# Cosine products of the rotary part read from the projection's PSUM banks in halves

**Profile.** How to read it: one execution, slowest core, us unless ns; L and a number is a source line. 1 busy time by engine, 2 the same in 40 slices (tenths; PEclk the granted TensorE clock), 3 DMA queues, 4 the chain that set the end, 5 groups by cost and what they waited for, 6 DMA issues and landing times. The chain is left out here.

```text
span 617.4 us, 6915 instructions; the slowest of 8 cores (612.2 to 617.4 us)
## 1 busy us (share of the span) xinstructions
PE 531.3 (86%) x2302; PEld 281.3 (46%) x2302; DVE 432.8 (70%) x814; ACT 277.5 (45%) x462; POOL 331.4 (54%) x158
## 2 busy tenths in 40 slices
PE   0846796878899989989989989999987997999985
PEld 0524453344445435445535445554444464444553
DVE  5666669547965965975894895764178667887575
ACT  2554543424444444445535444444443214888421
POOL 9300575745867797797797798887915000000000
PEclk9957899979999999999999999999999799999998
DMA  8174740461451262242243143000000000000000
GB/s 214 54 159 133 176 121 0 96 163 68 102 147 68 69 144 96 68 101 86 69 102 74 63 115 92 0 2 0 1 0 2 1 1 1 1 1 1 2 1 17
DMA packets 15957, 40.27 MB, mean 65 GB/s; under 512 B 3617, under 2 KB 6049, under 8 KB 15922
## 3 DMA queue, kind: packets, MB, share of 16 engines
q1 hardware_dynamic: 15922, 39.83, 25.2%
HBM read 6.20 MB, written 0.26 MB: 10 GB/s over the span
## 5 line engine op out<-in xcount | busy, mean ns | idle before, releaser
L598 POOL TENSOR_TENSOR prob_sum<-prob_sum,probs 128x1024 f32<-128x1024 f32 x92 | 239.7, 2605 | 56.4 <-ACT probs L672 49.4
L672 ACT ACTIVATE probs<-ps_s 128x512 f32<-128x512 f32 x256 | 143.9, 599 | 136.1 <-PE ps_s L852 131.6
L744 DVE TENSOR_REDUCE maxima<-ps_p 128x1 f32<-128x512 f32 x224 | 145.1, 682 | 83.7 <-PE ps_p L891 83.6
L860 PE MATMUL ps_o<-probs,v_tm 128*64 128x512 f32 x512 | 126.7, 616 | 0.0
L851 PE MATMUL ps_s<-q_hi_twice,k_hi_lo 128*128 128x512 f32 x256 | 109.9, 429 | 4.6 <-DMA q_lo_shift<-shift_fm 3.1
L891 PE MATMUL ps_p<-k_hi_lo,q_hi_twice 128*128 128x512 f32 x224 | 92.9, 433 | 24.1 <-DVE maxima L744 18.9
L852 PE MATMUL ps_s<-q_lo_shift,k_hi_one 128*128 128x512 f32 x256 | 102.7, 401 | 0.0
L891 PEld LDWEIGHTS ps_p<-k_hi_lo,q_hi_twice 128*128 128x128 f32 x224 | 42.6, 190 | 74.0 <-DVE maxima L744 35.2
L598 POOL TENSOR_TENSOR prob_sum<-probs 128x1024 f32<-128x1024 f32 x16 | 38.8, 2425 | 61.1 <-ACT probs L672 60.9
L1725 POOL TENSOR_TENSOR rest_fm<-h_fm_e,x_fm 128x256 f32<-128x256 f32 x2 | 1.4, 726 | 128.7 <-DVE h_fm_e L1754 128.7
L851 PEld LDWEIGHTS ps_s<-q_hi_twice,k_hi_lo 128*128 128x128 f32 x256 | 49.3, 192 | 38.4 <-issue 21.1
(11 more groups left out here) (274 smaller groups left out, 634.8 us busy)
## 6 DMA issues: line engine op xcount, KB each, us to landing
swapped<-rot SPq DMA_DIRECT2D x30, 256.0 KB, 2.4
q_hi_twice<-swapped SPq DMA_DIRECT2D x28, 256.0 KB, 4.4
k_hi_lo<-rot SPq DMA_DIRECT2D x16, 256.0 KB, 3.7
q_lo_shift<-rot SPq DMA_DIRECT2D x16, 256.0 KB, 4.6
k_hi_lo<-swapped SPq DMA_DIRECT2D x14, 256.0 KB, 3.7
k_hi_one<-swapped SPq DMA_DIRECT2D x14, 256.0 KB, 5.1
q_hi_twice<-q_hi_twice SPq DMA_DIRECT2D x4, 256.0 KB, 4.1
x_tm<-in_x SPq DMA_DIRECT2D x2, 256.0 KB, 3.8
```

Of the source, the lines that this page charges most:

```text
L598: pool.tensor_tensor(prob_sum[c][:], first[:], probs[u % 4][:], ALU.add).then_inc(added, 1)
L672: act.activation(probs[u % 4][:, h], ps_s[:, i % BANKS], ACT.Exp, scale=DH ** -0.5).then_inc(exp_done, 1)
L744: dve.tensor_reduce(maxima[:, c, j:j + 1], ps_p[:, bank], AX.X, ALU.max).then_inc(prep_read[bank], 1)
L860: last = pe.matmul(ps_o[own[h], :], t.v_tm[:, k], probs[u % 4][:, h], start=(k == 0), stop=(k == TT - 1))
```

**Timings so far.**

| what | us |
|---|---|
| time, median of 3 runs (lowest to highest) | 626.14 (625.66 to 628.76) |
| the profiled execution's own time | 619.22 |
| its span on the slowest core | 617.4 |
| PE busy in the span | 531.3 (86%) |
| DVE busy in the span | 432.8 (70%) |
| ACT busy in the span | 277.5 (45%) |
| POOL busy in the span | 331.4 (54%) |

**Computes.**

```python
h = layer_norm(x)                       # x: (4, 1024, 128)
c_q, c_kv = h @ w_down_q.T, h @ w_down_kv.T
q = (c_q @ w_up_q.T)  ->  (4, 16, 1024, 64)
k = (c_kv @ w_up_k.T) ->  (4, 16, 1024, 64)
v = (c_kv @ w_up_v.T) ->  (4, 16, 1024, 64)
e, o = x[..., 0::2], x[..., 1::2]       # rotary part, for q and for k
rot = stack([e * cos - o * sin, e * sin + o * cos], -1)
scores = einsum('bhqd,bhkd->bhqk', rot(q), rot(k)) / 8
out = softmax(scores) @ v               # then w_out, and + x
```

**Modification.** For pairs 2 to 7, VectorE multiplies each projected half (128x512) by the cosines straight from its PSUM bank, one or more slots after the projection, and writes to `h_fm` (queries) or `n_tm` (keys), buffers that nothing uses in the loop. The full-width `rot*cos` products of these pairs are gone. ScalarE's copy to `rot` stays, since the exchanged rows are made from it. A bank that held such a projection is free for its next use when both ScalarE and VectorE have read it, and TensorE waits for both. The sum reads the new buffers, and the sine products and sums move to other slots.

```diff
--- before.py
+++ after.py
@@ -189,7 +189,7 @@
 
     x_tm = t.x_tm = sb("x_tm", [P, TT, D])
     n_tm = t.n_tm = sb("n_tm", [P, TT, D])
-    h_fm = sb("h_fm", [P, S])
+    h_fm = t.h_fm = sb("h_fm", [P, S])
     wd = sb("wd", [P, 2, P])
     lnp = sb("lnp", [P, 2])
     ln = norm_buffers(sb, sem, "a_ln", TT)
@@ -332,17 +332,17 @@
         elif n == 0:
             self.maxima = [0] * 15 + [1, 1, 2, 1, 1] * 5 + [1, 1] + [0] * 6
             self.turn, self.project = 43, {22: [(0, 0)], 23: [(0, 1)], 25: [(1, 0)], 26: [(1, 1)]}
-            self.vector = rope_at(1, (0, 0, 0, 0, 0, 0), (1, 1)) | rope_at(2, (29, 31, 33, 35, 37, 39), (44, 46))
+            self.vector = rope_at(1, (0, 0, 0, 0, 0, 0), (1, 1)) | rope_at(2, (30, 33, 36, 39), (44, 46), (23, 24, 26, 27))
             self.act = {0: [("hi", 1, 0)], 1: [("hi", 1, 1)], 8: [("take", 2, 0)], 9: [("take", 2, 1)], 12: [("hi", 2, 0)], 14: [("hi", 2, 1)]}
         elif n == 1:
             self.maxima = [0] * 6 + [1, 1, 1, 1, 1, 1, 1, 1, 0] * 4 + [0] * 6
             self.turn, self.project = 43, {14: [(0, 0)], 15: [(0, 1)], 17: [(1, 0)], 18: [(1, 1)]}
-            self.vector = rope_at(3, (20, 23, 26, 29, 32, 35), (40, 44))
+            self.vector = rope_at(3, (22, 26, 30, 34), (40, 44), (15, 16, 18, 19))
             self.act = {5: [("take", 3, 0)], 6: [("take", 3, 1)], 10: [("hi", 3, 0)], 13: [("hi", 3, 1)]}
         else:
             self.maxima = [0] * 2 + [1, 1, 1, 1, 0] * 7 + [1, 1, 1, 1] + [0] * 7
             self.turn, self.project = 43, {11: [(0, 0)], 12: [(0, 1)], 14: [(1, 0)], 15: [(1, 1)]}
-            self.vector = rope_at(n + 2, (18, 21, 24, 27, 30, 33), (37, 44))
+            self.vector = rope_at(n + 2, (19, 23, 28, 32), (37, 44), (12, 13, 15, 16))
             self.act = {4: [("take", n + 2, 0)], 5: [("take", n + 2, 1)], 9: [("hi", n + 2, 0)], 12: [("hi", n + 2, 1)]}
         for i in range(2):
 
@@ -362,11 +362,14 @@
         return sum(self.maxima[:slot])
 
 
-def rope_at(m, rope, lo):
+def rope_at(m, rope, lo, cos_half=()):
 
     at = {}
+    for i, slot in enumerate(cos_half):
+        at.setdefault(slot, []).append(("cos_half", m, i))
+    names = ("sin", "add") if cos_half else ("sin", "cos", "add")
     for i, slot in enumerate(rope):
-        at.setdefault(slot, []).append((("sin", "cos", "add")[i % 3], m, i // 3))
+        at.setdefault(slot, []).append((names[i % len(names)], m, i // len(names)))
     for o, slot in zip((1, 0), lo):
         at.setdefault(slot, []).append(("lo", m, o))
     return at
@@ -409,7 +412,12 @@
             if slot == step.turn and n + 1 < PAIRS:
                 order += [("turn", n + 1)]
             order += [("project", n + 2, *oc) for oc in step.project.get(slot, ())]
-    return {use: (i % BANKS, i // BANKS) for i, use in enumerate(order)}
+    return {use: (i % BANKS, i // BANKS) for i, use in enumerate(order)}, dict(zip(order[BANKS:], order))
+
+
+def cos_halves(m, o, c):
+
+    return 4 * (m - 2) + 2 * o + c + 1
 
 
 def latent_attention(nc, ctx, t, d):
@@ -431,7 +439,8 @@
     k_hi_lo = [[sb(f"k_hi_lo{p}{h}", [P, S], F32R) for h in range(2)] for p in range(AHEAD)]
     q_lo_shift = [[sb(f"q_lo_shift{p}{h}", [P, S], F32R) for h in range(2)] for p in range(2)]
     k_hi_one = [[sb(f"k_hi_one{p}{h}", [P, S], F32R) for h in range(2)] for p in range(2)]
-    uses = bank_uses()
+    uses, use_before = bank_uses()
+    cos_part = [t.h_fm[:], t.n_tm[:].rearrange("p k f -> p (k f)")]
     t.prep_uses = [1 + max(before for bank, before in uses.values() if bank == i) for i in range(BANKS)]
 
     rot = [sb(f"rot{o}", [P, S]) for o in range(2)]
@@ -470,6 +479,7 @@
     swapped_in = [sem(f"b_swapped_in{o}") for o in range(2)]
     shuffled = sem("b_shuffled")
     sin_done, cos_done, rot_done = sem("b_sin"), sem("b_cos"), sem("b_rot")
+    cos_half_done = sem("b_cos_half")
     qk_done, exp_done, pv_done, added = sem("b_qk_done"), sem("b_exp_done"), sem("b_pv_done"), sem("b_added")
     o_copied, sum_done, recip_done, norm_done = sem("b_o_copied"), sem("b_sum_done"), sem("b_recip_done"), sem("b_norm_done")
     out_done, y_added = sem("b_out_done"), t.y_added
@@ -699,13 +709,25 @@
             wait_swap(m, o)
             dve.tensor_tensor(rot[o][:], rot[o][:], t.cos[:], ALU.mult).then_inc(cos_done, 1)
 
+        def rope_cos_half(m, i):
+            o, c = divmod(i, NQC)
+            bank, before = uses["project", m, o, c]
+            dve.wait_ge(prep_read[bank], before + 1)
+            if m > 2:
+                dve.wait_ge(rot_done, 2 * (m - 1) + o + 1)
+            half = slice(c * QC, (c + 1) * QC)
+            dve.tensor_tensor(cos_part[o][:, half], ps_p[:, bank], t.cos[:, half], ALU.mult).then_inc(cos_half_done, 1)
+
         def rope_add(m, o):
             dve.wait_ge(sin_done, 2 * m + o + 1)
             if m == 0:
                 dve.wait_ge(first_cos_done, o + 1)
                 x_cos = first_cos[o]
+            elif m >= 2:
+                dve.wait_ge(cos_half_done, cos_halves(m, o, NQC - 1))
+                x_cos = cos_part[o]
             else:
-                dve.wait_ge(cos_done, 2 * (m - 1) + o + 1)
+                dve.wait_ge(cos_done, o + 1)
                 x_cos = rot[o][:]
             dve.tensor_tensor(rot[o][:], x_cos, swapped[o][:], ALU.add).then_inc(rot_done, 1)
 
@@ -788,7 +810,7 @@
                 first = prob_sum[0]
             dve.tensor_tensor(prob_sum[0][:], first[:], probs[u % 4][:], ALU.add).then_inc(late_added, 1)
 
-        parts = {"add_late": add_late, "sin": rope_sin, "cos": rope_cos, "add": rope_add, "lo": lo, "normalise": normalise, "add_y": add_y}
+        parts = {"add_late": add_late, "sin": rope_sin, "cos_half": rope_cos_half, "cos": rope_cos, "add": rope_add, "lo": lo, "normalise": normalise, "add_y": add_y}
         for o in range(2):
             for part in (rope_sin, rope_add):
                 part(0, o)
@@ -824,6 +846,9 @@
             bank, before = uses[use]
             if before > 0:
                 pe.wait_ge(prep_read[bank], before)
+                kind, *of = use_before[use]
+                if kind == "project" and of[0] >= 2:
+                    pe.wait_ge(cos_half_done, cos_halves(*of))
             return bank
 
         def project(m, o, c):
```

**After the run.** Run time went up by 3.0%.

| what | before | after |
|---|---|---|
| time, median of four runs (us) | 625.9 | 639.76 |
| ratio to before, 95% interval | 1 | 1.0302 (1.0237 to 1.0367) |
| span of core 0 in the profiled execution (us) | 613.4 | 633.4 |
| DVE busy in the span of the slowest core (us) | 432.8 | 439.6 |

A forecast was written before the change was run, and what follows sets the result against it. TensorE was taken as the limit in the attention loop, losing time to VectorE. With 10 us of waits back and 8 us lost to held banks, about 2 us faster: 624 us, range 616 to 632.

The forecast's parts named there:

- the late part of the step loses 3.85 us of work: Second half of each of six attention steps: two cosine products of 1924 ns leave VectorE's unbroken work before the shift.
- The bank wait: Third projection of later steps waits until VectorE has read its bank: 7.4 us in four steps, 1 us more for first two.
- The chain of maximum, half, normalisation, maximum, half: VectorE's order before the third projection in later steps, moving its start from 288.96 to 292.1: about 1.8 us lost a step.
- The gain: TensorE's late waits for row maxima and the shift in the attention loop shrink: 10 of 24.3 us come back.

**Why the prediction was wrong.**

**What was forecast.** VectorE would lose 3.85 us of cosine products from the late part of each step and take on 2.7 us of halves in the early part. TensorE would get 10 us of waits back, the bank held for VectorE would cost 8 us, and the time would be 624 us, 2 us faster. Measured was 3.0% slower (ratio 1.030, 1.024 to 1.037). Below, the four later steps are the steps 2 to 5 of the attention loop. They took 197.5 us before and 215.7 us after, 18.2 us of the 20.0 us by which the span of core 0 grew.

**The main cause of the loss** is a term that the sum did not have: the slots. The change also moved VectorE's sine products by one slot, from 18 and 27 to 19 and 28 in the four later steps, and the sums from 24 and 33 to 23 and 32. In its new slot each sine product starts just behind a running sum of GpSimd and ends about 1.1 us after it. A product of 128x1024 with both inputs in SBUF went from 1211 to 3292 ns, 16.6 us for eight, which is more than the 15.3 us of cosine products removed. Two runs show that this is cause and not company. In the kernel before, with nothing changed but the slots, the sine products took 3292 ns and the ratio was 1.030. In the changed kernel, with nothing changed but the slots put back, they took 1215 ns and the ratio fell from 1.030 to 1.008.

**The step that failed** was "the late part of the step loses 3.85 us of work". It took the remaining products at the durations that they had in the kernel before. But the duration of an operation with two SBUF inputs depends here on its place beside GpSimd as well as on its shape. Over the four later steps VectorE was to be busy for 4.6 us less (4 times the difference of 3.85 and 2.7); it was busy for 11.0 us more (162.4 against 151.4). The rows of the kernel before could have warned: in these steps the sine products took 1211 ns, the cosine products 1913 ns and the sums 1694 ns on average, all over 1024 columns. The diff moved the operations, and the forecast passed over that.

**The bank wait was sized well, but it isn't the semaphore alone.** The chain of maximum, half, normalisation, maximum, half gave a loss of 1.8 us a step. Measured were waits of 10.9 us in four steps, 2.7 us a step against 0.7 us before, so 2.0 us. With the halves read from ScalarE's copy, so that TensorE waited only for ScalarE, it waited for the neighbouring maxima instead, 20.5 us of waits on the shared banks in place of 19.9 us in the four later steps. There the order of VectorE's work makes the delay. In the first two steps it was otherwise: with the halves read from the copy they ended about 6 us sooner than in the changed kernel.

**The gain was sized at about twice of what came, even with the old slots.** In the kernel before, TensorE waited 9.0 us for maxima in the four later steps, but 2.8 us of that is the early 0.7 us a step that the bank wait takes in and that is counted there. The late waits fell from 6.3 to 2.8 us with the old slots, 0.9 us a step. The forecast had 10 us in six steps, 1.7 us a step. Even so a step that ran at full clock took 49.5 us there and 49.4 us before. TensorE's idle time in it grew by about 1.0 us and its busy time fell by 0.9 us, which nothing here explains. That gain and loss nearly cancel in such a step, as the forecast had it, is in part luck.

**The granted clock was left out.** In the changed kernel the wait of up to 2.27 us came with a stretch of 0.50 (1.2 GHz) in each of the four later steps, and the same 725 matmuls took 191.6 instead of 183.7 us, 7.9 us of the 18.2 us that these steps grew by. What a stretch costs depends on who sets the pace. With the slots put back, steps 3 to 5 took 49.5 us at full clock and 51.0 to 51.2 us with one such stretch, about 1.6 us more, and the stretches are most of the loss that is left there. In the kernel before with only the slots changed, where VectorE sets the pace, a core without any stretch took 218.9 us for the four later steps and one with a stretch in each 218.6 us. The length of the wait alone doesn't decide: with the slots put back, a wait of 2.13 us on core 0 left the clock at 1.00 in step 2, and one of 2.13 us in step 3 didn't. The Trainium skill, "TensorE: Matmul & The Clock Gate" (Part 1: The HAM clock gate), knows the same two levels and lets recent activity choose between them. The trace agrees on the levels, with 0.39 and 0.63 us for one matmul.

**The second way to take most of the loss away.** With VectorE's first normalisation of each step moved behind the four halves, the longest bank wait was 1.2 us, two of four steps kept the full clock on core 0, and the ratio was 1.011, though the sine products still took 3140 ns. So the new slots are enough to bring the whole loss in the kernel before. In the changed kernel most of it went either way, by shorter sine products or by a shorter bank wait with less half clock behind it.

**Why VectorE waits for GpSimd.** The Trainium skill, "SBUF — State Buffer" (Who interferes with whom), says that a VectorE operation with two SBUF inputs contends with a GpSimd operation that reads SBUF, that the port pair they share is an exclusive lock, and that the order of issue decides which of them is held up. The traces agree. A sine product that started at 371.11, 0.18 us behind a sum of GpSimd that ended at 373.31, ended at 374.40, 1.09 us after it. One that started at 304.22 with GpSimd idle took 1.21 us. The cosine halves with one operand in PSUM took 674 to 692 ns in all 16 cases of core 0, and the four that ran in the middle of a GpSimd sum took 674 or 675 ns. With both operands in SBUF, read from ScalarE's copy in the middle of the same sums, these four took 1405 to 1562 ns.

**What stays open.** The parts (sine products, bank wait, clock) don't add. Slots put back gave 1.008, normalisation moved 1.011, both together 1.010. In the last, GpSimd waited 3.95 us or more for the moved normalisation, and its sums then met the sine products again (2021 ns). The intervals of the first two overlap, so a split of the 18.2 us into shares can't be given. The sine products and the sums were moved together in every run, never one alone. No run kept the new slots with GpSimd's sums out of the way. And nothing here shows why the first two steps got shorter with the halves read from ScalarE's copy: step 1 ended between 163.7 and 168.6 us in the two runs that had this, against 170.0 to 173.4 us in the kernel before. A kernel that has it in these two steps only wasn't run.

**What to carry to other kernels.**

Before a product over two SBUF tiles is priced or moved, look on the timeline whether GpSimd works at that moment: one slot decided here between 1.2 and 3.3 us. An operation added among the readers of rotating banks delays the banks behind it, so taking away its own semaphore may win nothing, as in the four later steps here (20.5 us of waits for 19.9 us); ask what else stands between the two reads. Try a re-slotting alone, without the rewrite that it comes with, since here it cost as much as everything together. And compare stretch by stretch: the kernel with the halves read from ScalarE's copy and the sine products in the old slots came out near the kernel before (1.004) because the first two steps won about 8 us and the four later steps lost 8.6 us.

**What the runs showed of the hardware.**

VectorE's sine products, with two SBUF inputs of 1024 columns, took 1.21 us alone and 3.3 us when they started 0.15 to 0.18 us behind a GpSimd sum of 2.4 us. A product of 512 columns in the middle of such a sum took 674 or 675 ns with one input in PSUM and 1405 to 1562 ns with both in SBUF. A gap of TensorE of 2.1 to 2.3 us was followed by half clock in most steps, and by none in one step of the same kernel with the same wait (2.13 us). Where TensorE set the pace, a stretch at half clock cost about 1.6 us of a step of 49.5 us. Where VectorE set it, a core at half clock for parts of each step finished the four later steps as soon as one at full clock (218.6 and 218.9 us).
